# Decay tiles in PSUM as scan input, and GpSimd makes both multiplies of a state in full

### What is the reference?

```python
# attention: 8 heads of width 64
scores = jnp.einsum('bdsh,bdth->bdst', q, k) / SCALE
weights = jax.nn.softmax(scores, axis=-1)
feats = jnp.einsum('bdst,bdth->bdsh', weights, v)
...
# state-space layer: 512 channels, 16 states, 512 steps
def step(state, inp):
    d, b, c, u = inp
    dA = jnp.exp(d[..., None] * A)
    state = state * dA + (d * u)[..., None] * b[:, None, :]
    y = jnp.einsum('bdn,bn->bd', state, c)
    return (state, y)
...
x = _layernorm(x + _L0_attn_ref(x, ...), axis=-1)
x = _layernorm(x + _L0_xattn_ref(ctx_1024, x, ...), axis=-1)
x = _layernorm(x + _L0_ffn_ref(x, ...), axis=-1)
```

### What was edited?

The decays go into two PSUM tiles `ps_d`, and the scans read them there; each decay waits for the scan that last read its bank, two scans earlier. To free two banks the scores have two instead of three and the transposed probabilities one instead of two, and TensorE makes the next scores after its transposes of the slot. GpSimd multiplies by B for all four tiles, and does so for state n + 1 before it multiplies state n by C. VectorE's multiply by B is gone.

```diff
--- before.py
+++ after.py
@@ -105,7 +105,6 @@
         tasks |= {8 * p - 6: ("q", p, "act"), 8 * p - 4: ("k", p, "act"), 8 * p - 2: ("v", p, "dve")}
     ahead = {5 + 2 * e: ("in", e, "act") for e in range(FT)} | {19 + 2 * e: ("dt", e, "act") for e in range(FT)}
     ahead |= {SN - 4: ("q", 0, "act"), SN - 2: ("k", 0, "act"), SN: ("v", 0, "dve")}
-    POOL = 2
     CONV, SILU, XP = 6, 14, 16
     RESID = NS - 2
     assert NH == 8 and not tasks.keys() & ahead.keys()
@@ -174,11 +173,12 @@
         rstd = sb("rstd", [P, ST])
 
         pp = [ctx.enter_context(nc.psum_tensor(f"p1_pp{i}", [P, 512], F32)) for i in range(2)]
-        ps_s = [ctx.enter_context(nc.psum_tensor(f"p1_ps_s{i}", [P, 512], F32)) for i in range(3)]
-        ps_t = [ctx.enter_context(nc.psum_tensor(f"p1_ps_t{i}", [P, 512], F32)) for i in range(2)]
+        ps_s = [ctx.enter_context(nc.psum_tensor(f"p1_ps_s{i}", [P, 512], F32)) for i in range(2)]
+        ps_t = ctx.enter_context(nc.psum_tensor("p1_ps_t", [P, 512], F32))
         ps_o = ctx.enter_context(nc.psum_tensor("p1_ps_o", [P, 512], F32))
-
-        wo_bank = [*ps_s, ps_o]
+        ps_d = [ctx.enter_context(nc.psum_tensor(f"p1_ps_d{i}", [P, 512], F32)) for i in range(2)]
+
+        wo_bank = [*ps_s, ps_d[0], ps_o]
         weights_in = {w: sig(f"weights_in1_{w}") for w in ("scan", "qkv", "wo")}
         a_ready = sig("a_ready")
         pads_ready = sig("pads_ready")
@@ -199,7 +199,6 @@
         dtu_ready = sig("dtu_ready", 1, base=1)
         y_begun = sig("y_begun", FT, base=FT)
         decay_ready = sig("decay_ready", NS * FT)
-        dbu_ready = sig("dbu_ready", NS)
         pool_dbu = sig("pool_dbu", NS)
         scanned = sig("scanned", NS * FT)
         hc_ready = sig("hc_ready", NS, primed=True)
@@ -362,20 +361,20 @@
                 def score(h, i):
                     p, r = h // 2, (h % 2) * HD
                     n = ST * h + i
-                    exp_ready.wait(pe, b, max(n - 2, 0))
+                    exp_ready.wait(pe, b, max(n - 1, 0))
                     if i == 0:
                         pp_free["act"].wait(pe, b, plan.count("k", p) if p else 0)
-                    scores_ready.inc(pe.matmul(ps_s[n % 3][:, :], qT[r:r + HD, p % 2, i * P:(i + 1) * P],
+                    scores_ready.inc(pe.matmul(ps_s[n % 2][:, :], qT[r:r + HD, p % 2, i * P:(i + 1) * P],
                                                kT[r:r + HD, p % 2, :], start=True, stop=True))
 
                 def turn(h, j):
                     n = ST * h + j
-                    probT_ready.wait(pe, b, max(n - 1, 0))
+                    probT_ready.wait(pe, b, n)
                     if j == 0:
                         normed.wait(pe, b, 3 * (h + 1))
                         normed_dve.wait(pe, b, 1 * (h + 1))
                     for i in range(ST):
-                        mm = pe.transpose(ps_t[n % 2][:, i * P:(i + 1) * P], prob[:, h % 2, i, j * P:(j + 1) * P], ident[:, :])
+                        mm = pe.transpose(ps_t[:, i * P:(i + 1) * P], prob[:, h % 2, i, j * P:(j + 1) * P], ident[:, :])
                     turned.inc(mm)
 
                 def weigh(p, j):
@@ -399,13 +398,13 @@
 
                 score(0, 0)
                 for s in range(SLOTS):
-                    if s + 1 < SN:
-                        score(*divmod(s + 1, ST))
                     if TURN <= s < SN + TURN:
                         turn(*divmod(s - TURN, ST))
                     p, j = divmod(s - WEIGH, 2 * ST)
                     if 0 <= p and j < ST:
                         weigh(p, j)
+                    if s + 1 < SN:
+                        score(*divmod(s + 1, ST))
                     if plan is inner and s == XP:
                         x_proj(b)
                     if s in plan.tasks:
@@ -413,6 +412,7 @@
                     if s in PARTIAL:
                         exp_ready.wait(pe, b, SN)
                         feats_ready.wait(pe, b, NPAIR - 1)
+                        scanned.wait(pe, b, NS * FT)
                         weigh_out(PARTIAL[s], range(NPAIR - 1))
                 feats_ready.wait(pe, b, NPAIR)
                 for i in range(ST):
@@ -509,7 +509,7 @@
                     max_ready.wait(act, b, n + 1)
                     if h >= 2 and i == 0:
                         turned.wait(act, b, ST * (h - 1))
-                    exp_ready.inc(act.activation(prob[:, h % 2, i, :], ps_s[n % 3][:, :], ACT.Exp,
+                    exp_ready.inc(act.activation(prob[:, h % 2, i, :], ps_s[n % 2][:, :], ACT.Exp,
                                                  bias=nmax[:, h % 2, i:i + 1], accum_out=rsum[:, h % 2, i:i + 1]))
 
                 def normalise(h, i):
@@ -521,15 +521,15 @@
                     turned.wait(act, b, n + 1)
                     if h >= 2:
                         weighed.wait(act, b, ST * (h // 2 - 1) + j + 1)
-                    probT_ready.inc(act.activation(probT[:, h % 2, j, :], ps_t[n % 2][:, :], ACT.Copy))
+                    probT_ready.inc(act.activation(probT[:, h % 2, j, :], ps_t[:, :], ACT.Copy))
 
                 def decays(slot):
 
                     n = slot // 2
-                    if n >= 2 and slot % 2 == 0:
-                        scanned.wait(act, b, FT * (n - 1))
-                    for e in ((2, 3) if slot % 2 == 0 else (0, 1)):
-                        decay_ready.inc(act.activation(decay[:, n % 2, e, :], dt[:, e, :], ACT.Exp, scale=a_neg[:, e, n:n + 1]))
+                    for k, e in enumerate((2, 3) if slot % 2 == 0 else (0, 1)):
+                        if slot:
+                            scanned.wait(act, b, 2 * slot + k - 1)
+                        decay_ready.inc(act.activation(ps_d[k][:, :], dt[:, e, :], ACT.Exp, scale=a_neg[:, e, n:n + 1]))
 
                 def copy_feats(p):
                     weighed.wait(act, b, ST * (p + 1))
@@ -548,8 +548,6 @@
                     if s % ST == EXP and ST < s <= SN + EXP:
                         for i in range(1, ST):
                             normalise(s // ST - 1, i)
-                    if s + 1 < SN:
-                        decays(s + 1)
                     if plan is inner:
                         if s == SILU:
                             silu_of_conv(b)
@@ -559,6 +557,8 @@
                             softplus(b, plan, s - SN - 1)
                     if s in plan.tasks and plan.tasks[s][2] == "act":
                         task(b, plan, *plan.tasks[s][:2])
+                    if s + 1 < SN:
+                        decays(s + 1)
 
                 for e in range(ST):
                     x1_ready.wait(act, b, e + 1)
@@ -642,7 +642,7 @@
                 def row_max(h, i):
                     n = ST * h + i
                     scores_ready.wait(dve, b, n + 1)
-                    max_ready.inc(dve.tensor_reduce(nmax[:, h % 2, i:i + 1], ps_s[n % 3][:, :], AX.X, ALU.max, negate=True))
+                    max_ready.inc(dve.tensor_reduce(nmax[:, h % 2, i:i + 1], ps_s[n % 2][:, :], AX.X, ALU.max, negate=True))
 
                 def invert_sums(h):
                     exp_ready.wait(dve, b, ST * (h + 1))
@@ -651,21 +651,12 @@
                     for i in range(1):
                         normed_dve.inc(dve.tensor_scalar(prob[:, h % 2, i, :], prob[:, h % 2, i, :], rinv[:, h % 2, i:i + 1], None, ALU.mult))
 
-                def make_dbu(n):
-                    bc_in[n % 4].wait(dve, b, 16 * (n // 4 + 1))
-                    y_added.wait(dve, b, max(n - 1, 0))
-                    if n == 0:
-                        dtu_ready.wait(dve, b, 0)
-                    dbu_ready.inc(dve.tensor_tensor(hbuf[:, n % 2, POOL:], dtu[:, POOL:], bc[:, n % 4, 0:1, :].to_broadcast([P, FT - POOL, S]), ALU.mult))
-
                 def scan(n, e):
                     decay_ready.wait(dve, b, FT * n + (e + 2) % FT + 1)
 
-                    if e == POOL:
-                        dbu_ready.wait(dve, b, n + 1)
-                    elif e == 0:
+                    if e == 2:
                         pool_dbu.wait(dve, b, n + 1)
-                    scanned.inc(dve.tensor_tensor_scan(hbuf[:, n % 2, e, :], decay[:, n % 2, e, :], hbuf[:, n % 2, e, :],
+                    scanned.inc(dve.tensor_tensor_scan(hbuf[:, n % 2, e, :], ps_d[e % 2][:, :], hbuf[:, n % 2, e, :],
                                                        0.0, ALU.mult, ALU.add))
 
                 def add_y(n):
@@ -681,7 +672,6 @@
                         row_max(*divmod(s, ST))
                         n = s // 2
                         if s % 2 == 0:
-                            make_dbu(n)
                             scan(n, 2)
                             scan(n, 3)
                         else:
@@ -762,17 +752,17 @@
                     y_added.wait(pool, b, max(n - 1, 0))
                     if n == 0:
                         dtu_ready.wait(pool, b, 0)
-                    pool_dbu.inc(pool.tensor_tensor(hbuf[:, n % 2, 0:POOL], dtu[:, 0:POOL], bc[:, n % 4, 0:1, :].to_broadcast([P, POOL, S]), ALU.mult))
```

(5 more changed lines are left out.)

### What did one profiled run look like?

How to read it: one execution, slowest core, us unless ns; L and a number is a source line. 1 busy time by engine, 2 the same in 40 slices (tenths; PEclk the granted TensorE clock), 3 DMA queues, 4 the chain that set the end, 5 groups by cost and what they waited for, 6 DMA issues and landing times. The chain is left out here.

```text
span 2794.3 us, 24739 instructions
## 1 busy us (share of the span) xinstructions
PE 2099.7 (75%) x7084; PEld 1094.0 (39%) x7085; DVE 1756.5 (63%) x2388; ACT 999.3 (36%) x2162; POOL 931.5 (33%) x378
## 2 busy tenths in 40 slices
PE   5566656656665556446999999999999985699990
PEld 2222222222222222223555455455545545466650
DVE  4999989998999899963544455345435433211116
ACT  4344334443344444322434245334424433111110
POOL 1566545662566366622110211121022103111105
PEclk8777867767776767667999999999999995799995
DMA  4111031102111111006000100000000008511215
GB/s 152 33 31 47 0 91 27 48 9 76 30 38 31 45 49 34 23 4 218 1 1 1 47 1 1 17 30 1 1 30 1 1 15 296 184 64 64 68 53 188
DMA packets 76665, 143.05 MB, mean 51 GB/s; under 512 B 7920, under 2 KB 18288, under 8 KB 76544
## 3 DMA queue, kind: packets, MB, share of 16 engines
q1 hardware_dynamic: 66560, 114.40, 12.5%
q0 software_dynamic: 5760, 18.88, 2.3%
q10 hardware_dynamic: 4224, 8.39, 0.8%
HBM read 114.12 MB, written 27.53 MB: 51 GB/s over the span
## 5 line engine op out<-in xcount | busy, mean ns | idle before, releaser
L773 POOL TENSOR_TENSOR p_hbuf<-p_hbuf,p_bc 128x2048 f32<-128x2048 f32 x64 | 406.4, 6350 | 390.9 <-DVE p_hbuf L668 390.9
L668 DVE TENSOR_TENSOR_SCAN p_hbuf<-p_decay,p_hbuf 128x512 f32<-128x512 f32 x256 | 437.6, 1749 | 7.4 <-ACT p_decay L532 3.6
L1252 DVE TENSOR_REDUCE p_nmax<-p_ps_s 128x1 f32<-128x128 f32 (+3 forms) x256 | 125.1, 489 | 388.7 <-PE p_ps_s L1060 388.3
L1311 POOL TENSOR_TENSOR p_roped<-p_part,p_cross 128x512 f32<-128x512 f32 x80 | 101.2, 1265 | 693.3 <-DVE p_part L1225 693.3
L378 PE MATMUL p_ps_t<-p_ident_sb,p_prob 128*128 128x128 f32 x512 | 107.6, 348 | 268.6 <-ACT p_prob L517 252.0
L659 DVE TENSOR_TENSOR p_hbuf<-p_dtu,p_bc 128x1024 f32<-128x1024 f32 x64 | 294.4, 4601 | 3.5 <-POOL p_dtu L756 3.5
L368 PE MATMUL p_ps_s<-p_kT,p_qT 64*128 64x512 f32 x256 | 180.4, 797 | 149.7 <-ACT p_prob L512 149.7
L1160 ACT ACTIVATE p_probT<-p_ps_t 128x512 f32<-128x512 f32 (+3 forms) x256 | 113.1, 442 | 391.1 <-PE p_ps_t L1068 390.5
L1033 PE MATMUL p_pp<-p_o_w,p_aT 128*128 128x512 f32 x512 | 231.3, 598 | 3.0 <-ACT p_aT L1166 3.0
L995 PE MATMUL p_pp<-p_q_w,p_hT 128*128 128x512 f32 x512 | 232.3, 600 | 0.7 <-ACT p_kT L1116 0.7
L378 PEld LDWEIGHTS p_ps_t<-p_ident_sb,p_prob 128*128 128x128 f32 x512 | 71.5, 174 | 384.3 <-issue 304.5
(11 more groups left out here) (214 smaller groups left out, 3697.7 us busy)
## 6 DMA issues: line engine op xcount, KB each, us to landing
p_bc<-bc_rows SPq DMA_DIRECT2D x64, 512.0 KB, 4.8
expert_rows<-p_hbuf SPq DMA_DIRECT2D x40, 256.0 KB, 2.0
p_wg_sb<-in_wgT SPq DMA_DIRECT2D x8, 704.0 KB, 10.7
p_wu_sb<-in_wuT SPq DMA_DIRECT2D x8, 704.0 KB, 10.5
p_xT_sb<-in_xT SPq DMA_DIRECT2D x4, 1024.0 KB, 5.4
p_xtok<-in_x SPq DMA_DIRECT2D x4, 1024.0 KB, 5.4
x<-p_xtok ACTq DMA_DIRECT2D x4, 1024.0 KB, 5.8
p_hn<-x SPq DMA_DIRECT2D x4, 1024.0 KB, 7.8
```

Source lines behind the costliest of these rows:

```text
L668: scanned.inc(dve.tensor_tensor_scan(hbuf[:, n % 2, e, :], decay[:, n % 2, e, :], hbuf[:, n % 2, e, :], 0.0, ALU.mult, ALU.add))
L773: hc_ready.inc(pool.tensor_tensor(hbuf[:, n % 2], hbuf[:, n % 2], bc[:, n % 4, 1:2, :].to_broadcast([P, FT, S]), ALU.mult))
```

### What were the times without the change?

| | before |
|---|---|
| time, median of 3 runs | 2790.28 us (2788.9 to 2796.51) |
| span of the profiled execution | 2794.3 us (the time of this execution alone wasn't kept; the three runs are above) |
| busy over the span: PE / VectorE / ScalarE / GpSimd | 2099.7 / 1756.5 / 999.3 / 931.5 us |
| the same from 400 to 640 us (240 us, first function) | 150.26 / 237.52 / 105.32 / 140.74 us |
| the same from 1320 us to the end (other functions) | 1316.78 / 581.24 / 480.77 / 257.92 us |
| L668, one scan of 128 x 512, x256 | 437.6 us, mean 1749 ns |
| L659, VectorE's multiply by B, 128 x 1024, x64 | 294.4 us, mean 4601 ns |
| L765, GpSimd's multiply by B, 128 x 1024, x64 | 210.0 us, mean 3282 ns |
| L773, GpSimd's multiply by C, 128 x 2048, x64 | 406.4 us, mean 6350 ns; idle before it 390.9 us, ended by the scan |
| L677, VectorE's addition to y, 128 x 2048, x64 | 144.9 us, mean 2264 ns |
| L645, row maximum of one score tile, 128 x 512, x128 | 86.5 us, mean 675 ns |
| L649 and L652, reciprocal and scaling, in the state from 694.70 us | 0.15 and 0.49 us |
| L596 and L599, one tile's convolution (1 + 3 instructions), at 740.32 us | 0.54 and 2.33 us |
| L532, ScalarE's decay, 128 x 512, x256 | 169.1 us, mean 712 ns |

### What did the forecast say?

A ring of VectorE and GpSimd, one turn per state, was taken to bound the attention-and-scan part. States +20, scaling +74 and convolutions +17 sum to +111 us; as some holds may resolve earlier, 2895 us was said, range 2835 to 2945.

### Faster or slower?

Faster: a run takes 3.3% less time than it did.

The changed kernel takes 2699.94 us (median of 4 runs, 2697.8 to 2702.38) against 2790.98 us before (4 runs, 2788.9 to 2796.51). The ratio is 0.9667, 95% interval 0.9653 to 0.9681: 91 us faster, where 105 slower was forecast.

The account below looks back on a forecast made before the run.

Parts of the forecast that it names:

- the scans, decays in PSUM, run unheld: Attention-and-scan part: scans reading decays from PSUM aren't held by GpSimd, 2.33 us a pair; if held, some 20.5 per state.
- a state costs GpSimd two full multiplies, 6.45 each: Attention-and-scan part, each state: two GpSimd multiplies with the addition to y between, 15.2 us, +0.4; +20 over some 50 states.
- the prediction's own sum: Per state: two full GpSimd multiplies, 6.45 each, plus the addition to y, 2.27, between them: 15.2 us.
- the prediction's own counts: Some 50 states; scaling in 7 states of each of 4 batches; convolution in two more states of each of three batches.
- the softmax scaling between the pairs of scans: Waits for the second multiply's end, then row maximum and scans: +3.3 us in place of 0.65, +74 us in all.
- The convolution steps: Held likewise, pushing later row maximum and scans (2.9 us) behind the second multiply in two states of three batches, +17 us.
- the rest of the kernel: The later two parts of the kernel, after attention and scan, were said not to be touched.

### Why was the prediction wrong?

Forecast were 2895 us, slower than before; measured were 2699.9, faster. What repeats is a state of the recurrence: four scans, GpSimd's multiplies and the addition to y. An ordinary state has nothing else between its scans but a row maximum; others also have a softmax scaling or a convolution step there.

The main cause of the measured outcome is the place of the decays. A scan with both operands in SBUF cannot run while a GpSimd multiply runs; with one operand in PSUM it can. Put into PSUM alone, with the multiply by B still split between the engines as before, the decays took the kernel from 2787.3 to 2680.8 us, 106 less. Moving the whole multiply by B to GpSimd, one state ahead, gained nothing: with the decays in SBUF it cost 98 us (2787.3 to 2885.6), with the decays in PSUM 19 us (2680.8 to 2699.9). The change did both, 2791.0 to 2699.9.

- Right: that the scans, decays in PSUM, run unheld. A pair of scans took 2.3 us beneath a GpSimd multiply; with the decays put back into SBUF and nothing else changed, the first pair took 6.63.
- Wrong, and the step that failed: "a state costs GpSimd two full multiplies, 6.45 each", which gave 15.2 us for an ordinary state, 0.4 more than before. Each takes 4.5, and the state 12.0, 2.9 less. The 6.45 was read from a multiply by C that started 0.16 us behind VectorE's addition to y, and 2 us of it were time in which GpSimd was held by that addition (the same multiply with no addition beside it took 4.50). The prediction saw the hold on VectorE's rows and read GpSimd's as pure work. The trace of before had the right price: the shortest of the 64 multiplies took 4501 ns, in the first state of a batch, where no addition runs beside it. In the changed kernel both multiplies start with VectorE idle or in instructions that don't hold them, and the medians are 4502 and 4509 ns; only the last multiply by C of each batch still starts 0.16 us behind an addition, and takes 6.48.
- With 4.5 in the prediction's own sum, the addition (2.3), the multiply by B (4.5) and, since they are now longer than the multiply by C, the scans with their row maximum (5.2) make 12.0, which is what was measured. An estimate of the whole by the prediction's own counts and these sizes: 50 states at 2.8 us less, 28 scalings at 1.8 more and 6 convolutions at 1.9 more are 80 us less than before, some 2710 us against 2699.9 measured. So this one term carries nearly the whole miss.
- Right in mechanism, too large in size: the softmax scaling between the pairs of scans is held until the multiply by C ends. It was to cost 3.3 us over an ordinary state; it costs 2.4 (14.4 against 12.0), since the multiply that holds it ends 2 us sooner. Before, it cost 0.6, so that part is a loss of 1.8 us in such a state, as foretold in sign, but of a state that has become 2.9 cheaper: 14.4 against 15.5. The mean scaling went from 993 to 2526 ns.
- The convolution steps: four states in three batches were to become some 3 us longer than before and became 1.0 to 1.1 shorter (16.7 and 17.2 against 17.7 and 18.3). The first step is held here too, for 2 us; it and the scaling share one hold where they meet.
- Right: nothing is won or lost in the rest of the kernel; 93.2 of the 94.4 us between the two profiled spans have been gained when the last multiply by C of the first function ends.
- Why the move of the multiply costs 19 us with the decays in PSUM: of the 19.2 us between the two profiled spans, 6.8 lie within the four batches, each counted from the start of its first multiply by C to the end of its last. There an ordinary state has 12.0 instead of 12.9 us, but those with a scaling or a convolution have 14.4, 16.7 and 17.2 instead of 13.4, 15.7 and 16.3, since the multiply that now ends behind the first pair of scans holds them. The larger part, 14.8, lies ahead of the first batch and between the batches, and 2.4 come back behind the fourth. Ahead of the first batch, where it is 4.0, the first scan waits for the full multiply by B until 69.21 us; with the split it started at 65.20. Between batches, where it is 10.8, the scaling of the layer norm is held by the full multiplies: 6.17, 6.09 and 10.25 us against 3.94, 3.94 and 3.92, together 10.7.
- The scans also waited 45.6 us for decays against 15.3 with the split, but most of that is no cost of its own: in the second batch the second pair of state 1 waited 6.27 against 1.54 and yet started 10.5 us after the first multiply by C against 10.1, as VectorE otherwise does its half multiply in that time.

### What carries over to other kernels?

When two engines can hold each other, the duration of either one's instruction is work plus holding; take its price from the shortest instance of its shape, or from one whose neighbour is idle, before it goes into a sum. A move of one operand into PSUM can be worth more than a move of work between the two engines, and the two should be timed apart: here the first alone was faster than both. And an instruction with its operands in SBUF that stands between two that are free of the hold brings the hold back to the chain.

### What did the runs show of the hardware?

- The hold works in both directions and looks like work in either row: the 128 x 2048 multiply of GpSimd took 4.50 us alone and 6.46 behind a 2.27 us addition of VectorE; VectorE's 128 x 512 scaling took 0.49 alone and 2.26 behind GpSimd's multiply. With the changed kernel's decays put back into SBUF, a multiply that started 0.09 us ahead of a scan ran its full 4.52 while the scan stood still.
- The softmax scaling has a single tensor operand and is held all the same, while a row maximum (0.68) and a bias addition from PSUM (0.68) under a multiply are not. The Trainium skill, "SBUF — State Buffer", section "Who interferes with whom", says that `tensor_scalar` in a two-port mode can contend and that `tensor_reduce` on this chip does not; these rows agree, though the row maximum here reads PSUM each time, so they don't test it on SBUF data.
- Reading the decays from PSUM costs the scan nothing: the shortest of 256 took 1189 ns from PSUM and 1190 from SBUF. ScalarE's exponential is slightly cheaper into PSUM, 688 ns on average against 712.
